# First pair's maximum by two engines, values begun ahead of the layernorm, context differences made in the first stage

## The diff under test

- The differences of context tiles move from GpSimd in `first_maxima` to GpSimd in `prepare`, beside VectorE's maxima. The split of the keys' weights moves to the end of GpSimd's work in `experts`.
- 18 of the 102 units of values are made and copied ahead of the transposes in `first_maxima`, while VectorE does the layernorm. The others go two behind each two entries; ScalarE and VectorE copy one each. The ring of staged units has 5 places for 4.
- The first pair's scores are taken as `many_heads` takes them: of two tiles of keys, the product with their difference goes through ReLU on ScalarE (`rise`), and VectorE adds the product with the first tile and takes the maximum in one pass of 512 columns. Each head and entry is one pass on one engine, and the heads are one entry apart. The last 260 keys are reduced on VectorE as before.
- The queries of both pairs are now finished before the loop starts.

```
+V_STAGE = 5
+V_EARLY = 18
...
+            step = chain(pool, dc_step)
+            pool.wait_ge(consts, 6)
+            pool.wait_ge(ctx_ready, 1)
+            for c in range(KCH):
+                at, width = c * BANK, chunk_width(c)
+                if c == 0:
+                    step(pool.tensor_copy(diff[:, 0:P], g.ctxT[:, 0:P]))
+                    step(pool.tensor_tensor(diff[:, P:BANK], g.ctxT[:, P:BANK], g.ctxT[:, 0:BANK - P], ALU.subtract))
+                else:
+                    step(pool.tensor_tensor(diff[:, 0:width], g.ctxT[:, at:at + width], g.ctxT[:, at - P:at - P + width],
+                                            ALU.subtract))
+                step(pool.tensor_copy(g.dc_hi[:, at:at + width], diff[:, 0:width]))
+                step(pool.tensor_tensor(g.dc_lo[:, at:at + width], diff[:, 0:width],
+                                        g.dc_hi[:, at:at + width].bitcast(F32), ALU.subtract))
...
+            pool.wait_ge(g.l1_in, 16 * len(g.l1_loads))
+            keys = g.w_kv[:, 0:HEADS * DH]
+            pool.tensor_copy(g.wk_hi[:, :], keys).then_inc(g.wk_split, 1)
+            pool.wait_ge(g.wk_split, 1)
+            pool.tensor_tensor(g.wk_lo[:, :], keys, g.wk_hi[:, :].bitcast(F32), ALU.subtract).then_inc(g.wk_split, 1)
...
+def staged_by(u):
+    late = u - V_EARLY
+    if late >= 0 and late % 2:
+        return 1, late // 2 + 1
+    return 0, u + 1 if late < 0 else V_EARLY + late // 2 + 1
+def pass_counts():
+    counts = [(0, 0)]
+    for e in range(ENTRIES + 1):
+        found = [pass_of(e, head) for head in range(2)]
+        scalar = sum(f is not None and f[2] for f in found)
+        vector = sum(f is not None and not f[2] for f in found)
+        counts.append((counts[-1][0] + scalar, counts[-1][1] + vector))
+    for blk in range(QT):
+        counts.append((counts[-1][0], counts[-1][1] + 1))
+    return counts
...
+        ahead = core.sb("ahead0", [P, 2, 2, BANK], F32R, ctx)
+        kt_last = core.sb("kt_last0", [P, CHUNK_TAIL], F32R, ctx)
+        rise = core.sb("rise0", [P, 2, BANK], ctx=ctx)
+        v_stage = core.sb("v_stage", [P, V_STAGE, BANK], ctx=ctx)
...
-            pool.wait_ge(g.l1_in, 16 * len(g.l1_loads))
-            keys = g.w_kv[:, 0:HEADS * DH]
-            pool.tensor_copy(g.wk_hi[:, :], keys).then_inc(wk_rounded, 1)
...
+            pool.wait_ge(xn_ready, 1)
             step(pool.memset(g.select[:, :, :], 0.0))
             for i in range(4):
                 step(pool.memset(g.select[32 * i:32 * i + 1, i // 2, (i % 2) * DH:(i % 2 + 1) * DH], 1.0))
-            for c in range(KCH):
-                at, width = c * BANK, chunk_width(c)
-                now = g.ctxT[:, at:at + width]
...
+            def values(u):
+                t, part, keys = early_unit(u)
+                if u >= 2:
+                    by, count = staged_by(u - 2)
+                    pe.wait_ge(v_staged[by], count)
+                pe.matmul(banks[0:keys, 6 + u % 2, :], g.ctxT[:, t * P:t * P + keys],
+                          g.w_kv[:, HEADS * DH + part * BANK:HEADS * DH + (part + 1) * BANK],
+                          start=True, stop=True).then_inc(v_full, 1)
             def keys_of_chunk(c):
-                width = chunk_width(c)
-                pe.matmul(banks[:, 4 + c % 2, 0:width], g.wk_hi[:, 0:P], g.ctx_r[:, c * BANK:c * BANK + width],
-                          start=True, stop=True).then_inc(kt_full, 1)
+                if c >= 2:
+                    pe.wait_ge(kt_ready, c - 1)
+                at = c * BANK
+                if c == CHUNKS:
+                    last = pe.matmul(banks[:, 4 + c % 2, 0:CHUNK_TAIL], g.wk_hi[:, 0:P], g.ctx_r[:, at:NK],
+                                     start=True, stop=True)
+                else:
+                    for j, x in enumerate((g.ctx_r, g.dc_hi)):
+                        tiles = x[:, at:at + BANK].rearrange("p (a two k) -> p a two k", a=2, two=2)[:, :, j, :]
+                        last = pe.matmul(banks[:, 4 + c % 2, j * PAIR:(j + 1) * PAIR].rearrange("p (a k) -> p a k", a=2),
+                                         g.wk_hi[:, 0:P], tiles, start=True, stop=True)
+                last.then_inc(kt_full, 1)
...
+            def slot_free(e):
+                if e >= 2:
+                    scalar, vector = done[e - 1]
+                    pe.wait_ge(max_act, scalar)
+                    if vector:
+                        pe.wait_ge(max_dve, vector)
+            def find_max(e):
+                if e % 16 == 0 and e < ENTRIES:
+                    pe.wait_ge(kt_ready, e // 8 + 2)
+                slot_free(e)
+                for head in range(2):
+                    found = pass_of(e, head)
+                    if found is None:
+                        continue
+                    d, blk, rising = found
+                    rows = slice(head * DH, (head + 1) * DH)
+                    last = pe.matmul(banks[:, 2 * (e % 2) + head, :], g.q1[0][rows, blk * P:(blk + 1) * P],
+                                     ahead[rows, d % 2, int(rising), :], start=True, stop=True)
+                last.then_inc(max_full, 1)
...
+            pe.wait_ge(g.l1_in, 16 * len(g.l1_loads))
+            pe.wait_ge(g.wk_split, 2)
+            for u in range(V_EARLY):
+                values(u)
+                if u in (3, 5):
+                    keys_of_chunk(u // 2 - 1)
             pe.wait_ge(xn_ready, 1)
             transpose_tiles(pe, banks[:, 0:2, :].rearrange("p b n -> p (b n)"), xn, g.ident, turned)
             pe.wait_ge(xnT_ready, 1)
             make_q(0, 2)
-            make_q(1, 6)
-            pe.wait_ge(q_hi_ready, 1)
-            for e in range(KCH * QT):
...
+            make_q(1, 0)
+            pe.wait_ge(q_hi_ready, 2)
+            pe.wait_ge(q_low_ready, 2)
+            for k in range((last_slot + 2) // 2):
+                for e in (2 * k, 2 * k + 1):
+                    if e <= ENTRIES:
+                        find_max(e)
+                    elif e <= last_slot:
+                        find_last(e - ENTRIES - 1)
+                    if e % 16 in (4, 8) and e // 16 + 1 < SPANS:
+                        keys_of_chunk(2 * (e // 16 + 1) + (e % 16 == 8))
+                    if e == 16 * (SPANS - 1) + 4:
+                        keys_of_chunk(CHUNKS)
+                for u in late_units(k):
+                    values(u)
...
+            def stage_values(u):
+                keys = early_unit(u)[2]
+                act.wait_ge(v_full, u + 1)
+                if u >= V_STAGE:
+                    act.wait_ge(g.v_out[u % V_STAGE], 16 * (u // V_STAGE))
+                act.activation(v_stage[0:keys, u % V_STAGE, :], banks[0:keys, 6 + u % 2, :], ACT.Copy).then_inc(v_act, 1)
+            def keep_rise(e):
+                for head in range(2):
+                    found = pass_of(e, head)
+                    if found is None or not found[2]:
+                        continue
+                    act.wait_ge(max_full, e + 1)
+                    if done[e][1]:
+                        act.wait_ge(max_dve, done[e][1])
+                    act.activation(rise[:, head, :], banks[:, 2 * (e % 2) + head, :], ACT.Relu).then_inc(max_act, 1)
+            for u in range(V_EARLY):
+                stage_values(u)
+                if u in (1, 7):
+                    square_root(act, stat, var_ready, root_ready, 1 + u // 7)
+                if u in (3, 5):
+                    keep_keys(u // 2 - 1)
             round_q(0, 2)
-            round_q(1, 6)
-            for e in range(KCH * QT):
-                c, blk = divmod(e, QT)
...
+            round_q(1, 0)
+            for k in range((last_slot + 2) // 2):
+                for e in (2 * k, 2 * k + 1):
+                    if e <= ENTRIES:
+                        keep_rise(e)
+                    if e % 16 in (4, 8) and e // 16 + 1 < SPANS:
+                        keep_keys(2 * (e // 16 + 1) + (e % 16 == 8))
+                    if e == 16 * (SPANS - 1) + 4:
+                        keep_keys(CHUNKS)
+                for u in late_units(k):
+                    if staged_by(u)[0] == 0:
+                        stage_values(u)
...
+            def larger(e):
+                for head in range(2):
+                    found = pass_of(e, head)
+                    if found is None or found[2]:
+                        continue
+                    d, blk, _ = found
+                    dve.wait_ge(max_full, e + 1)
+                    dve.wait_ge(max_act, done[e][0])
+                    dve.tensor_tensor_reduce(out=rise[:, head, :], in0=banks[:, 2 * (e % 2) + head, :],
+                                             in1=rise[:, head, :], scale=1.0, scalar=-3.0e38, op0=ALU.add, op1=ALU.max,
+                                             accum_out=g.maxbuf[:, head, blk, d:d + 1]).then_inc(max_dve, 1)
+            def reduce_last(blk):
+                e = ENTRIES + 1 + blk
+                dve.wait_ge(max_full, e + 1)
+                dve.tensor_reduce(g.maxbuf[:, :, blk, SPANS:SPANS + 1],
```

(124 more changed lines are left out.)

## The computation

```
x = x + xattn0(ctx, ctx, layernorm(x))                 # one head of 128; 1024 queries, 6404 keys
x = x + ffn0(layernorm(x))                             # 8 experts, the best 2 of each token
xn = layernorm(layernorm(x)) * ln_gamma + ln_beta      # [1024, 128]
q = xn @ w_q                                           # 16 heads of 64
k, v = split(ctx @ w_kv)                               # each [6404, 1024]
attn = softmax(q @ k.T / 8)                            # each head, over the 6404 keys
x = x + (attn @ v @ w_out + b_out) * tanh(gate)
x = x + ffn1(x)                                        # 128 -> 512 -> 128, ternary weights
```

## Baseline

| | before |
|---|---|
| median of 3 runs | 2542.11 us (2539.94 to 2542.33) |
| the profiled execution, its span | 2540.7 us, 2538.7 us |
| TensorE, VectorE, ScalarE, GpSimd busy | 94%, 71%, 58%, 42% |
| GpSimd busy, 24 to 90 us (the first maxima) | 0.98 us of 66 |
| VectorE in the loop: L905, 1024 columns | 1225 ns each |
| ScalarE: ReLU of 512 columns (L1276), copy of values (L882) | 598 ns, 597 ns |
| last maximum of the loop begins; first matmul of `many_heads` | 621.28 us; 625.46 us |
| v_scratch<-v_stage stores | 100 issues of 256 KB, 2.0 us to landing |

### One profiled run, no edit

How to read it: one execution, slowest core, us unless ns; L and a number is a source line. 1 busy time by engine, 2 the same in 40 slices (tenths; PEclk the granted TensorE clock), 3 DMA queues, 4 the chain that set the end, 5 groups by cost and what they waited for, 6 DMA issues and landing times. The chain is left out here.

```text
span 2538.7 us, 37457 instructions
## 1 busy us (share of the span) xinstructions
PE 2377.9 (94%) x12584; PEld 1238.0 (49%) x12584; DVE 1803.9 (71%) x2926; ACT 1483.1 (58%) x2007; POOL 1058.3 (42%) x925
## 2 busy tenths in 40 slices
PE   5899896799999999999999999999999999999996
PEld 3566596233544444444444444444444444444444
DVE  7533424786787787787787787878787878786563
ACT  0234232244777677767766776777676767765551
POOL 0000013400544554555454455445554545456880
PEclk7899898899999999999999999999999999999998
DMA  1000111244000000000000000000000000000002
GB/s 66 0 0 0 43 35 36 100 175 152 13 14 16 15 25 14 16 16 23 13 16 13 26 14 16 22 18 12 18 22 17 11 18 22 18 11 26 22 7 83
DMA packets 81742, 74.88 MB, mean 29 GB/s; under 512 B 4856, under 2 KB 65048, under 8 KB 81184
## 3 DMA queue, kind: packets, MB, share of 16 engines
q1 hardware_dynamic: 81568, 72.67, 8.6%
HBM read 41.71 MB, written 30.95 MB: 29 GB/s over the span
## 5 line engine op out<-in xcount | busy, mean ns | idle before, releaser
L1105 POOL TENSOR_TENSOR den<-den,p_ring 128x416 f32<-128x416 f32 (+1 forms) x800 | 970.7, 1216 | 846.8 <-ACT p_ring L1266 846.8
L1266 ACT ACTIVATE p_ring<-banks_d 128x1024 f32<-128x1024 f32 (+1 forms) x816 | 827.6, 1022 | 140.5 <-PE banks_d L1126 112.0
L1374 DVE TENSOR_TENSOR den<-den,p_ring 128x608 f32<-128x608 f32 (+1 forms) x800 | 852.6, 1071 | 40.6 <-ACT p_ring L1266 36.2
L1140 PE MATMUL banks_d<-p_ring,v 128*64 128x512 f32 (+1 forms) x3264 | 828.1, 611 | 0.0
L1350 DVE CUSTOM_DVE_ANT_0 rise<-banks_d,rise 128x512 f32<-128x512 f32 x672 | 462.3, 688 | 258.9 <-PE banks_d L1163 258.1
L1276 ACT ACTIVATE rise<-banks_d 128x512 f32<-128x512 f32 x672 | 401.7, 598 | 258.1 <-PE banks_d L1163 258.1
L1126 PE MATMUL banks_d<-q,kk 64*128 64x512 f32 x3264 | 540.2, 403 | 0.0
L1126 PEld LDWEIGHTS banks_d<-q,kk 64*128 64x128 f32 x3264 | 310.6, 186 | 89.4 <-ACT p_ring L1266 28.4
L1140 PEld LDWEIGHTS banks_d<-p_ring,v 128*64 128x64 f32 (+1 forms) x3264 | 183.2, 135 | 325.3 <-issue 240.3
L1163 PE MATMUL banks_d<-ahead,q 64*128 64x512 f32 x1344 | 308.3, 442 | 28.8 <-DVE maxbuf L1350 21.0
L1126 PE MATMUL banks_d<-q,kl 64*128 64x512 f32 x1632 | 334.2, 393 | 0.0
(11 more groups left out here) (219 smaller groups left out, 1863.6 us busy)
## 6 DMA issues: line engine op xcount, KB each, us to landing
v_scratch<-v_stage SPq DMA_DIRECT2D x100, 256.0 KB, 2.0
v<-v_scratch SPq DMA_DIRECT2D x96, 256.0 KB
o_scratch<-o_raw SPq DMA_DIRECT2D x8, 512.0 KB, 4.0
o_all<-o_scratch SPq DMA_DIRECT2D x8, 512.0 KB, 7.8
up<-in_c_fc SPq DMA_DIRECT2D x8, 256.0 KB, 2.7
down<-in_c_proj SPq DMA_DIRECT2D x8, 256.0 KB, 3.1
ctxT<-in_ctxT SPq DMA_DIRECT2D x1, 1602.0 KB, 11.9
ctxT<-in_ctxT SPq DMA_DIRECT2D x1, 1600.0 KB, 8.4
```

Of the source, the lines that this page charges most:

```text
L1105: pool.tensor_tensor(acc, acc, new, ALU.add).then_inc(den_pool, 1)
L1140: last = pe.matmul(o_banks[rows, h, :], v[0:keys, ci % VRING, t % 4, rows], p_ring[0:keys, G % RING, head * BANK:(head + 1) * BANK], start ...
L1266: act.activation(p_ring[0:keys, G % RING, :].rearrange("p (b n) -> p b n", b=2), s_banks[0:keys, 2 * h:2 * h + 2, :], ACT.Exp, scale=scale ...
L1374: dve.tensor_tensor(acc, acc, new, ALU.add).then_inc(den_vector, 1)
```

## Timing with the edit

Change in run time: -1.4%.

The changed kernel takes 2506.57 us (median of 4 runs, 2501.78 to 2508.02) beside 2541.03 us for the kernel before on the same chip: ratio 0.9861, interval 0.9847 to 0.9876, 34.5 us less. On another chip the same two kernels gave 2504.68 and 2543.91 us, ratio 0.9849.

The account below looks back on a forecast made before the run. The prediction took TensorE, not VectorE's reductions, to bound the loop of the first pair's maxima. From 2542.1 us it took 13 us for the loop and 11.4 us for the head: 2517.7, predicted as 2518 us, range 2511 to 2528.

Parts of the forecast that it names:

- The direction and the bound: First pair's maxima loop: TensorE bounds it, halving VectorE's work alone gives little; faster 0.96, same 0.02, slower 0.02.
- The step that failed: Loop: 42 pairs of entries keep two units each at 2 x 1.48 = 2.96 us, 124.3 us; whole loop 13 us less.
- The key matmuls: Loop of the first pair's maxima: key matmuls add 2.6 us to its 143 us.
- The pairs behind the values: Loop's last ten pairs, without values: elementwise work sets them, 15.6 us, with 0.5 us more at the end.
- The head: Before the loop: layernorm passes quicken without GpSimd beside them, early units fill TensorE's wait; loop starts 11.4 us earlier.
- The moved work: Differences, some 41 us of GpSimd, fit beside the first maxima, whose VectorE work reads PSUM and should not slow.
- The way to the other side: Loop: relay of ReLU and maximum not hidden under values, 3.6 us a pair instead of 2.96, 27 us more, 2545 us.

Follow-up runs that it names:

- the first profile: The changed kernel with nothing further changed, profiled in its quickest execution on the first chip: span 2500.0 us, beside 2538.7 for the kernel before.

## Review

### Why the time fell by more than was forecast

**The main cause.** The kernel went from 2541.03 to 2506.57 us by three things, all on TensorE's path through the stage of the first pair's maxima. First, TensorE now computes two entries of scores and then two units of values, where the two took turns; this is what the forecast left out. With this order alone, put into the kernel before, the time was 2527.45 us beside 2541.95: 14.5 us. With the turns put back into the changed kernel it was 2515.38 us, 8 to 11 us more. Second, GpSimd's differences no longer run beside the layernorm; run there again in the changed kernel, they raised a normalising pass from 0.34 us to 1.14 and 1.22 us and the kernel to 2519.48 us. Third, 18 units of values fill TensorE's wait for the layernorm; with 8 instead, the kernel took 2512.39 us. Dividing the maxima between ScalarE and VectorE is worth little: with VectorE alone the kernel took 2507.75 us, and 2504.68 with both on the same chip. These prices need not add up, and the earlier split of the keys' weights, the fifth place in the ring and all 18 early units against none were not tried alone.

**The direction and the bound.** The prediction said that TensorE bounds the loop, that VectorE's shorter work would give little there, and that a faster kernel was nearly certain. That held. Before, an entry took 1.48 us of unbroken TensorE work while VectorE was busy 1.23 us of it; with the old turns put back into the changed kernel an entry took 1.48 us again, although VectorE had half the columns. An entry is two score matmuls of 512 columns, one for each head.

**The step that failed.** The forecast for the loop took 0.43 us for an entry's scores and 1.05 us for a unit of values as prices of the work, and carried them over: 2.96 us for two entries, 13 us gained in all. These prices hold that of a passage between matmuls of 64 rows and of 128 rows. Four score matmuls in a row take 0.67 us and two units in a row 1.91 us, so two entries take 2.58 us, 0.38 less, which is two passages of 0.19. The 42 pairs with values took 42 x 0.38 = 16 us less than forecast. The key matmuls gave some back: placed between two entries' scores, with two passages more, they cost 3.19 - 2.58 = 0.6 us for each of ten chunks, 6.1 us for the 2.6 forecast. The pairs behind the values took 17.0 us for 16.1. Together the loop gained 24.7 us in the first profile and not 13. In the other it gained 21.8; its granted clock was 0.54 for the first 7.3 us. The diff showed the new order; what was missing was to ask what a unit's 1.05 us holds beside its two passes of 0.43 us.

The Trainium skill, TensorEngine Tiling (Array Packing), section Key Properties, says: "Changing tiling mode (not just tile) drains the TensorE". The traces agree with it: passages between full-array matmuls, fp32r keys to fp32 values, show no such cost (0.12 us for a key matmul of 256 columns that values follow), while scores to keys and scores to values do, about 0.2 us each. A change of type alone is therefore not the cause. That the array drains was not seen by itself. What the trace of the changed kernel does show is the load of the weights (PEld, 0.19 us). Within one shape, and from keys to values, it starts while the matmul before it runs; at a passage between the shapes, at all 80 looked at in this loop, it starts with its own matmul:

```profile
433.21 0.28 PE L870 MATMUL banks_m<-dc_hi,wk_hi 128*128 128x256 f32 x1
433.33 1.02 PE L856 MATMUL banks_m<-w_kv,ctxT 128*128 128x512 f32 x2
433.21 0.31 PEld L856 LDWEIGHTS banks_m<-w_kv,ctxT 128*128 128x128 f32 x2
...
501.45 0.60 ACT L970 ACTIVATE rise<-banks_m 128x512 f32<-128x512 f32 x1 [0.35 <-DVE maxbuf L1013]
502.53 0.19 PEld L897 LDWEIGHTS banks_m<-ahead,q 64*128 64x128 f32 x2 [0.76 <-ACT rise L970]
502.53 0.50 PE L897 MATMUL banks_m<-ahead,q 64*128 64x512 f32 x2
```

The price of a passage is about one such load that nothing hides. Whether it is that load alone, or also the array running empty, stays open. ScalarE, named in the line, was done at 501.45 + 0.60 = 502.05 us and is not what the scores waited for.

**The head.** The forecast was 11.4 us less, because the normalising passes, slow beside GpSimd, become quick and the wait left is filled with values; measured were 13.6. The mechanism held, nearly with its sizes: transposes 18.6 us after the layernorm's start (20.2 forecast), a pass at 0.34 us (0.38 worked out), the rest of the head 8.5 us for 9. The granted clock may have a part in the last: it was 0.58 in this stretch before and 1.00 after, while TensorE now also finishes both queries ahead of the loop.

The Trainium skill, SBUF — State Buffer, section Who interferes with whom, says that VectorE and GpSimd share a pair of ports under an exclusive lock, that copies and `tensor_scalar` can take it, that a `tensor_tensor` with both inputs in SBUF contends with GpSimd's reads, and that `tensor_reduce` does not on trn2. The traces agree as far as they go: the passes of `tensor_scalar` took 1.08 and 1.14 us beside GpSimd and 0.34 us without it, the `tensor_tensor` of 1024 columns 2.31 and 1.23 us, and the reductions of 2048 columns, from PSUM, 2.282 us either way. The lock itself, and a copy slowed by GpSimd, no run here shows.

**The moved work.** The prediction said that some 41 us of GpSimd's work would fit beside the first maxima at no cost. There it held: it took 39 us, the reductions kept their length and the following stage began 0.6 us later, as much as the stage's own start had slipped. The stage of the first pair's maxima began at 426.4 us in both profiles of the changed kernel, though, for 425.1 before. Whether the moved work has a part in these 1.3 us is not shown.

**The way to the other side,** that the relay of ReLU and maximum would not hide under the values, did not happen: VectorE was busy 79.75 of 114.4 us and TensorE never waited for it there.

### What to carry to other kernels

Where TensorE is the bound, look at the start times of successive matmuls and compare one between its like with one behind a matmul of another shape: a price that appears only at changes between shapes is paid per change, and grouping matmuls of one shape as far as the PSUM buffers allow takes part of it away. Look then for what the new order puts between two of a kind, as the keys here. Put GpSimd's work beside VectorE instructions that do not slow (here reductions from PSUM) rather than beside a layernorm on the path. And before dividing an engine's work, test whether it is the one that ends last: here the division gave some 3 us of 34.

### What was not expected of the hardware

- A passage between 64-row and 128-row matmuls costs about 0.2 us at full clock, and the weights are not loaded ahead of it: two units of values and four scores take 2.58 us grouped and 2.96 us in turns.
- 6.6 us of idle TensorE ahead of the transposes went with a granted clock of 0.63 over the following 12.5 us, so that fewer early units made a longer head, 28.8 us for 27.0 from its first matmul to the loop's.
- The same kernel began its loop at a granted clock of 1.00 in one execution and 0.54 in another, and the loops differ by 3 us.
